# Transposed normed rows stored once in fp32 and loaded by two passes; raw rows under the exponentials; target rows kept

### What is the reference?

```python
xn = layernorm(x)
# two graph convolutions over the same edges, each mixed with its input (0.9 new, 0.1 old)
gnn = L0_gnn_ref(xn, edges, edge_weight, W1, b1, W2, b2)
# attention with a softmax of the keys over all rows, a gate from a small MLP, a projection
k = softmax(xn @ Wk, axis=rows); context = per_head(k.T @ v)
gate = sigmoid(gelu(layernorm(xn) @ Wg1 + bg1) @ Wg2 + bg2)
mix = (q @ context) * gate @ Wproj + bproj
x2 = x + gnn + mix
# a layer of |.| and sign products: sign(s @ sw) * (|n| @ |w|) + bias
out = x2 + L0_ffn_ref(layernorm(x2), ffn_w, ffn_b)
```

### What does the change do?

Pass 1 copies the transposed rows from PSUM to an fp32 tile, stores that to DRAM, and makes both parts from it on VectorE. Passes 2 and 3 load it and split it themselves: ScalarE the high part, VectorE the rest. Pass 2 no longer normalises or transposes: the exponentials are scaled row by row by the reciprocal deviation as they leave PSUM and multiply the raw rows, and the mean is taken off the sums once, at the start of pass 3. The rows that start the second sum (xb) are made from raw rows by one multiply-add with two constants of the row, two rows of four on ScalarE, two on VectorE. Pass 2 writes the target rows of the scatter into the table of edges; in pass 3 GpSimd copies them from there. The core of the diff, pass by pass:

```diff
-        xth_d, xtl_d = dram("xth_d", (TILES, P, 2 * TILE)), dram("xtl_d", (TILES, P, 2 * TILE))
+        xT_d = dram("xT_d", (TILES, P, 2 * TILE))
...
+                def store_turned(a):
+                    if not a.live():
+                        return
+                    sp.wait_ge(xT_r, 2 * (a.t + 1))
+                    sp.dma_start(of_tile(xT_d, a.t), xTf[a.u][:, :, :].rearrange("p c n -> p (c n)")).then_inc(xT_out[a.u], 16)
...
                     load_x(a.ahead(4))
+                    store_turned(a)
                     store(a.ahead(-1))
...
                 def rest(a):
                     if not a.live():
                         return
-                    for c in range(2):
-                        dve.wait_ge(hi_r, 2 * a.t + c + 1)
-                        last = v.tensor_tensor(xTl[a.b][:, c, :], pT[:, c, :], xTh[a.b][:, c, :].bitcast(f32), ALU.subtract)
-                    last.then_inc(lo_r, 1)
+                    dve.wait_ge(xT_r, 2 * (a.t + 1))
+                    after(dve, pq_p, ROWS * (a.t - 1))
+                    v.tensor_copy(xTh[a.b][:, :, :], xTf[a.u][:, :, :]).then_inc(hi_r, 1)
+                    dve.wait_ge(hi_r, a.t + 1)
+                    v.tensor_tensor(xTl[a.b][:, :, :], xTf[a.u][:, :, :], xTh[a.b][:, :, :].bitcast(f32), ALU.subtract).then_inc(lo_r, 1)
...
                     if a.live():
                         pe.wait_ge(xn_r, a.t + 1)
-                        after(pe, lo_r, a.t)
+                        after(pe, xT_r, 2 * a.t)
                         turn(te, pT, xn[a.b], xT_p)
...
+                def take_turned(a):
+                    if not a.live():
+                        return
+                    after(act, xT_out[a.u], 16 * a.i)
+                    after(act, lo_r, a.t - 3)
                     for c in range(2):
                         act.wait_ge(xT_p, 2 * a.t + c + 1)
-                        a_.activation(xTh[a.b][:, c, :], pT[:, c, :], ACT.Copy).then_inc(hi_r, 1)
+                        a_.activation(xTf[a.u][:, c, :], pT[:, c, :], ACT.Copy).then_inc(xT_r, 1)
...
                 def load_tile(a):
                     if a.live():
-                        after(sp, xn_r, a.t - 3)
-                        after(sp, xb_r, a.t - 3)
-                        sp.dma_start(flat(xt[a.u]), tile_rows(x, a.t)).then_inc(x_in[a.u], 16)
+                        after(sp, lo_r, a.t - 3)
+                        sp.dma_start(xTf[a.u][:, :, :].rearrange("p c n -> p (c n)"), of_tile(xT_d, a.t)).then_inc(x_in[a.u], 16)
                         after(sp, row_r, a.t - 3)
                         piece = drow_d[2 * P * a.t:2 * P * (a.t + 1)] if a.fixed() else drow_d[bass.ds(a.t * (2 * P), 2 * P)]
                         sp.dma_start(drow[a.u][:, :], piece.rearrange("(a n) -> a n", a=1).partition_broadcast(P)).then_inc(x_in[a.u], 16)
+                        after(sp, xb0_r, a.t - 3)
+                        after(sp, xb1_r, a.t - 3)
+                        after(sp, g_p, a.t - 3)
+                        sp.dma_start(flat(xt[a.u]), tile_rows(x, a.t)).then_inc(x_in[a.u], 16)
...
                 def store(a):
                     if not a.live():
                         return
-                    sp.wait_ge(lo_r, a.t + 1)
-                    sp.dma_start(of_tile(xth_d, a.t), xTh[a.b][:, :, :].bitcast(f32).rearrange("p c n -> p (c n)")).then_inc(tile_out[a.b], 16)
-                    sp.dma_start(of_tile(xtl_d, a.t), xTl[a.b][:, :, :].bitcast(f32).rearrange("p c n -> p (c n)")).then_inc(tile_out[a.b], 16)
                     if a.fixed() and a.t == TILES - 1:
 
-                        sp.wait_ge(tile_out[1 - a.b], 48 * (TILES // 2))
-                    sp.wait_ge(xb_r, a.t + 1)
+                        sp.wait_ge(tile_out[1 - a.b], 16 * (TILES // 2))
+                    sp.wait_ge(xb0_r, a.t + 1)
+                    sp.wait_ge(xb1_r, a.t + 1)
                     sp.dma_start(tile_rows(agg2_d, a.t), flat(xb[a.b])).then_inc(tile_out[a.b], 16)
 
                 def step(a):
+                    store(a)
                     load_tile(a.ahead(3))
-                    store(a)
...
                 def base(a):
                     if not a.live():
                         return
-                    dve.wait_ge(xn_r, a.t + 1)
-                    after(dve, tile_out[a.b], 48 * a.uses())
-                    v.scalar_tensor_tensor(xb[a.b][:, :, :], xn[a.u][:, :, :], KEEP * KEEP, xt[a.u][:, :, :], ALU.mult, ALU.add).then_inc(xb_r, 1)
+                    dve.wait_ge(x_in[a.u], 48 * (a.i + 1))
+                    dve.wait_ge(roots_r, a.t + 1)
+                    after(dve, tile_out[a.b], 16 * a.uses())
+                    for r in DVE_ROWS:
+                        last = v.tensor_scalar(xb[a.b][:, r, :], xt[a.u][:, r, :], roots[a.u][:, ROWS + r:ROWS + r + 1],
+                                               roots[a.u][:, 2 * ROWS + r:2 * ROWS + r + 1], ALU.mult, ALU.add)
+                    last.then_inc(xb1_r, 1)
...
                 def rest(a):
                     if not a.live():
                         return
-                    for c in range(2):
-                        dve.wait_ge(hi_r, 2 * a.t + c + 1)
-                        last = v.tensor_tensor(xTl[a.b][:, c, :], pT[:, c, :], xTh[a.b][:, c, :].bitcast(f32), ALU.subtract)
-                    last.then_inc(lo_r, 1)
+                    dve.wait_ge(hi_r, a.t + 1)
+                    v.tensor_tensor(xTl[a.b][:, :, :], xTf[a.u][:, :, :], xTh[a.b][:, :, :].bitcast(f32), ALU.subtract).then_inc(lo_r, 1)
...
+                v.tensor_scalar(st_all[:, :, ROWS:2 * ROWS], st_all[:, :, 0:ROWS], KEEP * KEEP, 1.0, ALU.mult, ALU.add)
+                v.tensor_scalar(st_all[:, :, 2 * ROWS:3 * ROWS], st_all[:, :, 2 * ROWS:3 * ROWS], KEEP * KEEP, None, ALU.mult)
+                v.tensor_scalar(last_rstd[:, :], st_all[:, TILES - 1, 0:ROWS], tailmask[:, 0:1], None, ALU.mult).then_inc(st_r, 1)
...
-                def transposes(a):
-                    if a.live():
-                        pe.wait_ge(xn_r, a.t + 1)
-                        after(pe, lo_r, a.t)
-                        turn(te, pT, xn[a.u], xT_p)
...
                     for c in range(2):
                         for r in range(ROWS):
-                            last = te.matmul(pG[:, c, :], en[a.b][:, r, c * P:(c + 1) * P], xn[a.u][:, r, :],
+                            last = te.matmul(pG[:, c, :], en[a.b][:, r, c * P:(c + 1) * P], xt[a.u][:, r, :],
                                              start=r == 0, stop=r == ROWS - 1)
...
                 def step(a):
                     keys(a)
-                    transposes(a.ahead(1))
                     exp_sums(a.ahead(-1))
                     edge_sums(a)
                     exp_rows(a)
...
-                def normalize(a, rows):
-                    if not a.live():
-                        return
-                    if 0 in rows:
-                        act.wait_ge(x_in[a.u], 32 * (a.i + 1))
-                        act.wait_ge(roots_r, a.t + 1)
-                        after(act, g_p, a.t - 3)
-                        after(act, xb_r, a.t - 3)
-                    for r in rows:
-                        last = a_.activation(xn[a.u][:, r, :], xt[a.u][:, r, :], ACT.Identity,
-                                             bias=roots[a.u][:, 2 * ROWS + r:2 * ROWS + r + 1], scale=roots[a.u][:, r:r + 1])
-                    if ROWS - 1 in rows:
-                        last.then_inc(xn_r, 1)
+                def base(a):
+                    if not a.live():
+                        return
+                    act.wait_ge(x_in[a.u], 48 * (a.i + 1))
+                    act.wait_ge(roots_r, a.t + 1)
+                    after(act, tile_out[a.b], 16 * a.uses())
+                    for r in ACT_ROWS:
+                        last = a_.activation(xb[a.b][:, r, :], xt[a.u][:, r, :], ACT.Identity,
+                                             bias=roots[a.u][:, 2 * ROWS + r:2 * ROWS + r + 1], scale=roots[a.u][:, ROWS + r:ROWS + r + 1])
+                    last.then_inc(xb0_r, 1)
 
                 def first_parts(a):
                     if not a.live():
                         return
+                    act.wait_ge(x_in[a.u], 48 * (a.i + 1))
                     after(act, k_p, a.t - 1)
-                    after(act, tile_out[a.b], 48 * a.uses())
-                    for c in range(2):
-                        act.wait_ge(xT_p, 2 * a.t + c + 1)
-                        a_.activation(xTh[a.b][:, c, :], pT[:, c, :], ACT.Copy).then_inc(hi_r, 1)
+                    a_.activation(xTh[a.b][:, :, :], xTf[a.u][:, :, :], ACT.Copy).then_inc(hi_r, 1)
...
-                    for r in range(0, ROWS, 2):
-                        scale = tailmask[:, 0:1] if a.fixed() and a.t == TILES - 1 else 1.0
-                        last = a_.activation(en[a.b][:, r:r + 2, :], pE[:, r // 2, :].rearrange("p (r n) -> p r n", r=2), ACT.Copy, scale=scale)
+                    for r in range(ROWS):
```

(127 more changed lines are left out.)

7 lines of the change are left out of this document (2 added, 5 removed).

### What did one profiled run look like?

The page is one execution under the profiler, slowest core; times in us unless marked ns, Lnnn a source line. Parts: engine busy times, 40 slices in busy tenths (PEclk is TensorE's granted clock), DMA queues, the critical chain, the costliest instruction groups (busy, mean ns, idle before and its releaser), DMA issues. The chain is left out here.

```text
span 3414.3 us, 68947 instructions
## 1 busy us (share of the span) xinstructions
PE 3203.7 (94%) x17506; PEld 2717.1 (80%) x17506; DVE 2698.1 (79%) x7635; ACT 2144.2 (63%) x4025; POOL 2075.2 (61%) x2383
## 2 busy tenths in 40 slices
PE   7879999999799999999989999999999969999998
PEld 4558888888688888888878888888888857777777
DVE  8967777777588888888857777777777769999997
ACT  0047777666588888888855555555555547777776
POOL 0046666666566676666645656666665647777776
PEclk9989999999899999999999999999999989999999
DMA  1046666666699999999979999999999957777775
GB/s 45 4 159 231 225 233 230 226 224 229 235 318 318 314 314 320 316 317 314 316 232 322 305 306 309 303 308 305 305 310 304 294 189 245 250 246 250 248 248 183
DMA packets 326632, 883.45 MB, mean 259 GB/s; under 512 B 47676, under 2 KB 125309, under 8 KB 326583
## 3 DMA queue, kind: packets, MB, share of 16 engines
q1 hardware_dynamic: 245047, 778.35, 65.9%
q0 software_dynamic: 81536, 104.53, 15.0%
HBM read 467.86 MB, written 414.85 MB: 259 GB/s over the span
## 5 line engine op out<-in xcount | busy, mean ns | idle before, releaser
L1224 POOL DMA_INDIRECT agg_d<-m_comb,m_rowi x196 | 330.9, 1688 | 324.7 <-ACT m_comb L1441 118.4
L877 POOL DMA_INDIRECT h_d<-k_comb,k_rowi x196 | 339.6, 1733 | 220.6 <-ACT k_comb L1105 177.9
L1526 POOL TENSOR_TENSOR f_x2b<-f_x,ffnb_row 128x256 f32<-128x256 f32 x392 | 357.2, 940 | 134.6 <-issue 72.1
L1624 PE MATMUL f_pA<-wabsT,f_absx 128*128 128x256 f32 x1568 | 370.9, 379 | 0.0
L582 POOL TENSOR_TENSOR g_roots<-g_ve,minus_half 128x8 f32<-128x8 f32 x98 | 164.1, 1675 | 322.6 <-DVE g_ve L657 313.1
L1008 PE MATMUL k_pG<-k_xn,k_en 128*128 128x256 f32 x1568 | 354.8, 379 | 1.4 <-ACT k_en L1099 1.4
L1624 PEld LDWEIGHTS f_pA<-wabsT,f_absx 128*128 128x128 f32 x1568 | 298.0, 190 | 41.9
L1008 PEld LDWEIGHTS k_pG<-k_xn,k_en 128*128 128x128 f32 x1568 | 290.3, 190 | 37.1 <-ACT k_en L1099 1.6
L763 ACT ACTIVATE g_qs<-g_pPQ,g_dv 128x256 f32<-128x256 f32 x392 | 185.6, 473 | 211.6 <-PE g_pPQ L725 153.2
L204 PE MATMUL g_pPQ<-wpq_hi,g_xTh 128*128 128x512 f32 x784 | 317.3, 405 | 0.0
L204 PE MATMUL g_pPQ<-wpq_lo,g_xTh 128*128 128x512 f32 x784 | 311.1, 397 | 0.0
(11 more groups left out here) (271 smaller groups left out, 9575.5 us busy)
## 6 DMA issues: line engine op xcount, KB each, us to landing
h_d<-g_h SPq DMA_DIRECT2D x98, 528.0 KB
m_h<-h_d SPq DMA_DIRECT2D x98, 528.0 KB, 4.8
g_xt<-in_x SPq DMA_DIRECT2D x98, 512.0 KB, 5.3
q_d<-g_qs SPq DMA_DIRECT2D x98, 512.0 KB
k_xt<-in_x SPq DMA_DIRECT2D x98, 512.0 KB, 6.2
xth_d<-k_xTh SPq DMA_DIRECT2D x98, 512.0 KB, 3.8
xtl_d<-k_xTl SPq DMA_DIRECT2D x98, 512.0 KB, 4.7
agg_d<-k_xb SPq DMA_DIRECT2D x98, 512.0 KB, 6.3
```

Source lines behind the costliest of these rows:

```text
L877: pool.indirect_dma_start(h1_d[:, :], where, comb[a.b][:, c, :], None, compute_op=ALU.add).then_inc(scattered, 16)
L1224: pool.indirect_dma_start(agg2_d[:, :], where, comb[a.b][:, c, :], None, compute_op=ALU.add).then_inc(scattered, 16)
L1526: last = pool.tensor_tensor(x2b[a.b][:, r, :], x2[a.u][:, r, :], ffnb_row[:, :], ALU.add)
L1624: last = te.matmul(halves(pA)[:, r, :], absx[a.b][:, k, r * P:(r + 1) * P], wabsT[:, k, :], start=False, stop=r % 2 == 1 and k == 1)
```

### How fast was the old version?

| | |
|---|---|
| median of 3 runs | 3415.76 us (3410.22 to 3417.28) |
| the profiled execution | 3416.07 us, span 3414.3 us |
| TensorE busy (weight load) | 3203.7 us, 94% (2717.1 us, 80%) |
| VectorE, ScalarE, GpSimd busy | 79%, 63%, 61% |
| moved by DMA | 883.45 MB, mean 259 GB/s |

### What was predicted before the run?

The prediction took TensorE, busy nearly throughout passes 1 to 3, as the bound, so only its work or waits count. 3416 - 65 (pass 2) - 25 (pass 3) + 5 (pass 1) = 3331 us, 8 times in 10 between 3275 and 3405.

### Did it help?

The edit cost 8.6% of the run time.

The kernel became slower: 3706.26 us median (3701.92 to 3717.09, 4 runs) against 3414.66 us (3410.22 to 3417.28, 4 runs), ratio 1.086 with a 95% interval of 1.0831 to 1.0889. The profiled executions, 3717.09 and 3416.07 us, lie 301 us apart. The passes show where. Each is measured in the trace from the first to the last weight load of a product that runs through the whole pass: g_pPQ, k_pK and m_pO with the high part of the rows, f_pA.

The account below looks back on a forecast made before the run.

Parts of the forecast that it names:

- The new split costs VectorE two halves of 683 ns a tile, in idle time: Pass 3: splitting the loaded rows takes VectorE two halves of 683 ns a tile, in time it has idle.
- forecast 25 us shorter: Pass 3: half of TensorE's wait for the rest of the hidden rows should go, 25 us over the pass.
- its opening: All passes: only work taken off TensorE, or a wait of TensorE, counts; ScalarE–VectorE moves below the tile's period are worth nothing.
- The part about the wait of TensorE's gate product for the hidden rows: Pass 3: TensorE waits 31.7 us of 600 for the rest of the hidden rows; half should go.
- 65 us saved: Pass 2: without eight transposes a tile, 8.70 us a tile becomes 8.05, VectorE and ScalarE being close behind TensorE.
- the 102 us that the prediction had for the transposes: Pass 2: eight transposes of k_xn on TensorE, 1.04 us a tile, 102 us over 98 tiles, not all expected back.
- 5 us more: Pass 1: a 512 KB store at a DMA share of 0.65 and a VectorE copy lengthen the pass by 5 us.
- The way to the other side: Passes 1 and 2: ScalarE's order keeps pass 2 at 8.70 us, VectorE limits pass 1; about 3430 us, slower given 0.09.
- the 39 us put on it: Pass 1: VectorE, 5.3 of 6.9 us a tile, becomes the limit at 7.3, costing 39 us.

### Why was the prediction wrong?

The main cause first: in pass 3 VectorE makes the low part of the next tile's transposed rows (the split) behind the gating of this tile, and TensorE waits 2.2 us a tile for it. With that one line moved ahead of the gating, and nothing else, the kernel took 3434.33 us instead of 3706.26 us, and pass 3 971.5 us instead of 1232.8 us. That is 272 us of the 292 us lost.

**"The new split costs VectorE two halves of 683 ns a tile, in idle time" (pass 3, forecast 25 us shorter, measured 270 us longer).** This is the step that failed: the split was put at nothing because VectorE had time to spare, in line with its opening, that an operation moved between ScalarE and VectorE is worth nothing as long as both stay below the tile's period. The size was about right (1.22 us for 1.37), and VectorE did stay below the period. But idle time in a fixed order belongs to a place in that order. The split stood behind an operation that waits for TensorE, ScalarE and VectorE in turn, and became the first operand of TensorE's next tile. Before the change TensorE took that operand from a DMA, started three tiles ahead, and no engine's order stood between. The busy shares couldn't show this: VectorE ended at 64% in this pass. What the prediction should have worked out is the path from the gate product to the next tile's first product: gate 1.27 us, gating 1.22 us, split 1.22 us, 3.7 us in all, against the half of a projection that TensorE had left, 1.65 us in the tile of the timeline. The part about the wait of TensorE's gate product for the hidden rows, half of which was to go, was right in kind only: with the line moved it fell from 0.72 to 0.53 us a tile, and a new wait of 0.2 us for the split took that back.

The granted clock fell in this pass from 1.00 to 0.90, the lower level of 1.2 GHz lying behind the waits. TensorE's waits come to 215 us over the pass, less than the 261 us that the moved line gives back. The lower clock is the one other difference seen in the pass, and it came back to 1.00 by itself when the wait was gone. No run measured the two apart. An estimate from windows of 500 and 800 us of the pass, scaled to the whole of it: TensorE was idle 208 us and busy 1025 us, and with the line moved, for the same products, idle 32 us and busy 940 us, so some 175 us went with the waits and some 85 us with the slow products.

**Pass 2, "65 us saved" by eight transposes a tile that TensorE no longer does.** The transposes did go, but the pass became only 7 us shorter (up to 33 in other profiled executions with the same pass 2). The prediction looked for the next limit on ScalarE and VectorE. It was the chain of GpSimd's scatters: each waits for the landing of the one before, 2.0 us between two issues, 6.0 us to land and some 0.8 us around them, about the 8.70 us a tile that TensorE needed before. With every second tile's scatters sent to another array, which pass 3 doesn't read, so that only those of two tiles before had to have landed, pass 2 took 763.4 us instead of 823.8 us with the serial chain, and TensorE was busy 450 of 450 us. That is 87 us less than the 850.6 us before the change: more than the 65 us forecast, less than the 102 us that the prediction had for the transposes. So the saving was there to be had; what was missing in the sum was a loop with no busy engine in it. The Trainium skill (DMA: Bandwidth & Descriptors, Rules for kernel authors) says why such a chain is there: an accumulating DMA reads its destination and writes it later, so another to the same bytes has to wait for its semaphore. No run here breaks that rule; the two arrays go round it.

**Pass 1, "5 us more" for a 512 KB store and a VectorE copy.** It was 35 us. GpSimd gathers the edges' degrees by a small DMA and, in its fixed order, waits for its landing before it serves the others. In the second half of the pass this loop sets the time of a tile: with a landing of 4.8 us it just fitted into TensorE's 7.0 us before the change, and with 5.6 us it takes 7.8 us. With the gathered values used one tile later, pass 1 took 678.0 us, less than before the change, so neither the store nor VectorE's longer split slows it by itself. Without the store, and with the order as it was, the gather landed in 4.7 us in the second half and the pass took 688.9 us. An attempt to let only one other operation of GpSimd pass the wait gave back 8 us and moved the wait on. The Trainium skill (DMA: Bandwidth & Descriptors, Latency and other measured facts) has the fixed cost of a DMA rise with the load on the memory. In the first half of the pass the runs agree in direction: the gather landed in 2.5 us at a DMA share of 0.66 before the change and in 3.4 us at 0.89 after it. But load isn't all: before the change it landed in 4.8 us in the second half, at a share of 0.63.

**The way to the other side** was named, at about 3430 us: ScalarE's order keeps pass 2 at 8.70 us a tile, and VectorE becomes the limit of pass 1 at 7.3 us a tile. Pass 2 did stay near that, but by the scatters. In pass 1 VectorE rose only from 5.3 to 6.0 us a tile; the 39 us put on it also rest on a tile of 6.9 us, where 682.0 us make 7.0 us a tile and so about 30 us. The wait in pass 3, which made nine tenths of the loss, was not among the ways named.

With the split ahead of the gating and the gather given a tile more, the kernel took 3410.16 us beside 3413.34 us before: with both new waits repaired, the change is worth about nothing. Pass 2, where it was to gain most, is held by its scatters; both repairs and the two arrays together were not run.

### What carries over to other kernels?

When an operand that came by DMA is made by an engine instead, its place in that engine's order matters more than its length: put it ahead of the first operation that waits for the consumer's own latest results, and add up that path before looking at busy shares. When the fullest engine loses work, look for loops through a DMA's landing (issue, landing, next issue): they are busy on no engine, and stand just behind it. When a pass gets a transfer more, look whether some in-order engine waits for the landing of a small one, and use its result a tile later; here that gave back 36 us. And read a landing or a wait by stretches of a pass: a median over the whole of it can mix a stretch where nothing waits with one where everything does.

### What did the runs show of the hardware?

- With a wait of TensorE of 2.2 us in every tile of pass 3, the granted clock was 0.86 in two of three windows of 12.6 us, 1.00 in the third, and 0.90 over the pass; where it was lower, products of 512 columns started 0.42 us apart instead of 0.24. With the wait at 0.2 us it was 1.00.
- An accumulating scatter of 128 rows lands 6.0 us after its issue in pass 2 after, and 5.9 before (medians), while the core's DMA moved 255 and 317 GB/s.
- A gather of 128 single words in pass 1 landed in 2.5 us before the change and 3.4 us after it from 250 to 550 us, and in 4.8 and 5.6 us from 650 to 850 us (medians).
- The fp32 to fp32r copy of 128x1024 took VectorE 0.69 us, ScalarE 1.06 us. GpSimd's power of 128x8 in pass 1 of the kernel after took 1.86 to 2.03 us where 0.32 to 0.50 us of it lay beside this copy on VectorE (300 to 350 us), and 1.68 us where none did (700 to 750 us); whether the copy is the cause was not tried.
